# A one-layer token tower on one core: centred embeddings moved to GpSimd, stores as 256 KB runs, no warm-up products

### Which function is being tuned?

```python
h = level_emb[levels(token_ids)] * 0.15                    # 64 x 128 tokens, 32 levels, 256 channels
h = h + attention(layernorm(h), Wq, Wkv, Wproj, bproj)     # 16 heads, values rounded to 1/16
logits = layernorm(h) @ gate_w.T + gate_b                  # 8 experts, the best 2 kept
h = h + sum_e softmax(kept logits)[e] * (layernorm(h) @ expert_w[e] + expert_b[e])
```

### What was edited?

The embeddings are centred on GpSimd (`embc`), the projection's bias on ScalarE ahead of the block (`bpc`), and GpSimd adds them to `hbc`; before, ScalarE centred their sum `hb` inside the block. The products on `hb` stand behind the first expert half instead of at the block's start. The four warm-up products are gone. The rounds of half 0 stand between the two contraction halves of an expert product. A round takes even tokens in one half of a bank and odd tokens in the other, so a partition of `stage` holds two neighbouring tokens, 2 KB in a row in DRAM. In the front some instructions change places, and `start` and `end` become one tile `span`.

```diff
 # SyncE
-    sp.dma_start(out[b0:b0 + 2].rearrange("b n c -> n b c"), stage[:, b0:b0 + 2, :])\
-        .then_inc(stored, 16)
+    sp.dma_start(out[b0:b0 + 2].rearrange("b (p h) c -> (b p) (h c)", h=2),
+                 stage[:, b0:b0 + 2, :].rearrange("p b c -> p (b c)")).then_inc(stored, 16)
 # GpSimd
+    pool.wait_ge(emb_in, 16)
+    p.tensor_scalar(embc[:, :], emb_s[:, :], mv1[:, 0:1], SCALE_EMB, ALU.subtract, ALU.mult).then_inc(embc_ready, 1)
+    pool.wait_ge(embc_ready, 1)
+    pool.wait_ge(bpc_ready, 1)
+    p.tensor_tensor(hbc[:, :], embc[:, :], bpc[:, :], ALU.add).then_inc(hbc_ready, 1)
 # ScalarE
-    to_int8("v")
     act.wait_ge(s_ps, 1)
...
     a.activation(sb16[:, :, :], s8[:, :, :], ACT.Copy).then_inc(s16_ready, 1)
+    to_int8("v")
+    act.wait_ge(bp_in, 16)
+    a.activation(bp_copy[:, :], bp[:, :], ACT.Copy, scale=-1 / C, accum_out=bp_mean[:, :]).then_inc(bp_mean_ready, 1)
+    act.wait_ge(bp_mean_ready, 1)
+    a.activation(bpc[:, :], bp[:, :], ACT.Identity, bias=bp_mean[:, :]).then_inc(bpc_ready, 1)
...
-    act.wait_ge(hb_ready, 1)
-    a.activation(hb_copy[:, :], hb[:, :], ACT.Copy, scale=-1 / C, accum_out=hb_mean[:, :])\
-        .then_inc(hb_mean_ready, 1)
-    act.wait_ge(hb_mean_ready, 1)
-    a.activation(hbc[:, :], hb[:, :], ACT.Identity, bias=hb_mean[:, :]).then_inc(hbc_ready, 1)
 # TensorE
-    ins = mm(x_bank(t, r, i)[:, half * C:(half + 1) * C], pick[q, t, 2 * r + half, :],
-             res[q, t, :], start=True, stop=True)
+    tokens = pick[q, t, 2 * r:2 * r + 2, :].rearrange("s b (p h) -> s h (b p)", h=2)[:, half, :]
+    ins = mm(x_bank(t, r, i)[:, half * C:(half + 1) * C], tokens, res[q, t, :], start=True, stop=True)
...
-    embedded(0)
-    if first: (products for ps_v)
     embedded_down(0)
     if first:
-        warm(WARM[0], 4)
+        (products for ps_v)
     heads_down(0)
     values(0)
     if first:
         pe.wait_ge(flag_ready, 1)
         mm(ps_deep, ...)
-        warm(WARM[1], 5)
     project_down(0)
+    experts(0, 0, k0)
+    embedded(0)
     project(0)
-    experts(0, 0, k0)
     heads_down(1)
     experts(0, 0, k1)
     logits(0)
+    embedded(1)
     experts(0, 1, k0)
     values(1)
-    embedded(1)
...
     experts(1, 0, k0)
     expand(0, 0)
     experts(1, 0, k1)
-    experts(1, 1)
+    experts(1, 1, k0)
     expand(0, 1)
+    experts(1, 1, k1)
     gates(1)
-    experts(1, 2)
+    experts(1, 2, k0)
     expand(0, 2)
+    experts(1, 2, k1)
```

More of the change, by code:

```diff
@@ L74, in layer_kernel @@
         lev_p = sb("lev_p", [128, 1])
-        turn = sb("turn", [B, 1])
         last = sb("last", [B, 1])
+        turn = sb("turn", [B, 2])
         col = sb("col", [128, 128])
@@ L113, in layer_kernel @@
         lev_max = sb("lev_max", [B, 1])
-        used = sb("used", [B, 128], BF16)
+        used = sb("used", [B, 1], BF16)
         off = sb("off", [B, 1])
-        start = sb("start", [B, 1])
-        end = sb("end", [B, 1])
-        offB = sb("offB", [B, 128], BF16)
+        span = sb("span", [B, 2])
+        off16 = sb("off16", [B, 1], BF16)
         deep_flag = sb("deep_flag", [B, 1], BF16)
@@ L146, in layer_kernel @@
         hb = sb("hb", [L, C])
-        hb_copy = sb("hb_copy", [L, C])
-        hb_mean = sb("hb_mean", [L, 1])
+        bp_copy = sb("bp_copy", [L, C])
+        bp_mean = sb("bp_mean", [L, 1])
+        bpc = sb("bpc", [L, C])
+        embc = sb("embc", [L, C])
         hbc = sb("hbc", [L, C])
@@ L198, in layer_kernel @@
         ps_cnt = bank[4][:, 0:16]
-        ps_off = bank[5][0:B, 0:128]
-        ps_end = bank[5][0:B, 128:129]
+        ps_off = bank[5][0:B, 0:2]
         ps_deep = bank[7][0:1, 128:129]
@@ L239, in layer_kernel @@
         past_ready, bsel_ready, lsel_ready = sem("past_ready"), sem("bsel_ready"), sem("lsel_ready")
-        tok_done, hi_ready, parts_ready = sem("tok_done"), sem("hi_ready"), sem("parts_ready")
+        consts_ready, tok_done, hi_ready, parts_ready = (
+            sem("consts_ready"), sem("tok_done"), sem("hi_ready"), sem("parts_ready"))
         ext_ready, den_ready, rden_ready, p16_ready, pc_ready = (
@@ L255, in layer_kernel @@
         k8_ready, q8_ready, qb_ready, v8_ready = sem("k8_ready"), sem("q8_ready"), sem("qb_ready"), sem("v8_ready")
-        offB_ready, half_ready, biased = sem("offB_ready"), sem("half_ready"), sem("biased")
+        off_ready, half_ready, biased = sem("off_ready"), sem("half_ready"), sem("biased")
         cntB_ready, cnt2_ready = sem("cntB_ready"), sem("cnt2_ready")
-        hb_mean_ready, hbc_ready = sem("hb_mean_ready"), sem("hbc_ready")
+        bp_mean_ready, bpc_ready, embc_ready, hbc_ready = (
+            sem("bp_mean_ready"), sem("bpc_ready"), sem("embc_ready"), sem("hbc_ready"))
         ex_ready, z8_ready, zq_ready, xT_ready = sem("ex_ready"), sem("z8_ready"), sem("zq_ready"), sem("xT_ready")
@@ L282, in rounds_before @@
             return n if t == 0 else n - 1
-        WARM = 2, 2
         MOVES = NT * ROUNDS * QG
@@ L290, in act_moved, with first_batch @@
             return sum(by_act(m) for m in range(n))
+        def first_batch(n):
+            t, r, i = n // (QG * ROUNDS), n // QG % ROUNDS, n % QG
+            return GB * (QG * t + i) + 2 * r
         block = ctx.enter_context(nc.Block())
@@ L316, in _ @@
                                  .broadcast_to([32, GB * N])).then_inc(levB_in[t], 16)
[L318 to L324, removed]
-                    sp.dma_start(out[b0:b0 + 2].rearrange("b n c -> n b c"), stage[:, b0:b0 + 2, :])\
-                        .then_inc(stored, 16)
[L328 to L331, removed]
+            for n in range(MOVES):
+                if by_act(n):
+                    sp.wait_ge(act_staged, act_moved(n + 1))
+                else:
+                    sp.wait_ge(dve_staged, n + 1 - act_moved(n))
+                b0 = first_batch(n)
+                sp.dma_start(out[b0:b0 + 2].rearrange("b (p h) c -> (b p) (h c)", h=2),
+                             stage[:, b0:b0 + 2, :].rearrange("p b c -> p (b c)")).then_inc(stored, 16)
             sp.wait_ge(deep_ready, 1)
@@ L336, in _ @@
                 for g in range(B // 4):
-                    sp.dma_start(out[4 * g:4 * g + 4].rearrange("b n c -> n b c"), stage[:, 4 * g:4 * g + 4, :])\
-                        .then_inc(stored, 16)
-                sp.wait_ge(stored, 16 * (MOVES + B // 4))
+                    for b0 in (4 * g, 4 * g + 2):
+                        sp.dma_start(out[b0:b0 + 2].rearrange("b (p h) c -> (b p) (h c)", h=2),
+                                     stage[:, b0:b0 + 2, :].rearrange("p b c -> p (b c)")).then_inc(stored, 16)
+                sp.wait_ge(stored, 16 * (MOVES + B // 2))
             sp.wait_ge(stored, 16 * MOVES)
@@ L352, in _ @@
             p.memset(mhalf[:, :], -0.5).then_inc(mhalf_ready, 1)
+            pool.wait_ge(consts_ready, 1)
+            p.iota(gcol[:, :, :], pattern=[[-GB * int(FAR), NG], [1, GS]], base=0, channel_multiplier=int(FAR),
+                   allow_small_or_imprecise_dtypes=True).then_inc(gcol_ready, 1)
+            pool.wait_ge(tok_done, 1)
             p.iota(lev_table[:, :, :, :], pattern=[[0, 1], [1, L], [0, 16]], base=0, channel_multiplier=0,
                    allow_small_or_imprecise_dtypes=True).then_inc(table_ready, 1)
-            p.iota(gcol[:, :, :], pattern=[[-GB * int(FAR), NG], [1, GS]], base=0, channel_multiplier=int(FAR),
-                   allow_small_or_imprecise_dtypes=True).then_inc(gcol_ready, 1)
             pool.wait_ge(ones_ready, 1)
-            pool.wait_ge(tok_done, 1)
             o = ones[0:B, 0:B]
@@ L364, in _ @@
                                 channel_multiplier=-1).then_inc(below_half, 1)
+            pool.wait_ge(mhalf_ready, 1)
+            pool.wait_ge(ve1_ready, 1)
+            p.tensor_tensor(rs1[:, :], ve1[:, :], mhalf[0:L, :], ALU.pow).then_inc(rs1_ready, 1)
             for i, m in enumerate((below, upto)):
@@ L368, in _ @@
                                 channel_multiplier=1).then_inc(below_ready, 1)
-            pool.wait_ge(mhalf_ready, 1)
-            pool.wait_ge(ve1_ready, 1)
-            p.tensor_tensor(rs1[:, :], ve1[:, :], mhalf[0:L, :], ALU.pow).then_inc(rs1_ready, 1)
             p.iota(scol[:, :, :], pattern=[[0, NG], [1, GS]], base=0, channel_multiplier=0,
                    allow_small_or_imprecise_dtypes=True).then_inc(scol_ready, 1)
+            pool.wait_ge(emb_in, 16)
[3 more added lines that the diff above has]
+            p.tensor_tensor(hbc[:, :], embc[:, :], bpc[:, :], ALU.add).then_inc(hbc_ready, 1)
             def one_block(blk):
@@ L479, in move @@
                             act.wait_ge(o_ps, n + 1)
-                            b0 = GB * (QG * t + i) + 2 * r
+                            b0 = first_batch(n)
                             a.activation(stage[:, b0:b0 + 2, :].rearrange("p b c -> p (b c)"), x_bank(t, r, i),
@@ L535, in _ @@
             v.tensor_scalar(ident[:, :], col[:, :], part_f[:, 0:1], None, ALU.is_equal).then_inc(ident_ready, 1)
```

(88 more changed lines are left out.)

### Where does the old version spend its time?

How to read it: one execution, slowest core, us unless ns; L and a number is a source line. 1 busy time by engine, 2 the same in 40 slices (tenths; PEclk the granted TensorE clock), 3 DMA queues, 4 the chain that set the end, 5 groups by cost and what they waited for, 6 DMA issues and landing times.

```text
span 66.4 us, 981 instructions
## 1 busy us (share of the span) xinstructions
PE 39.8 (60%) x286; PEld 21.7 (33%) x286; DVE 41.1 (62%) x139; ACT 24.9 (38%) x60; POOL 6.1 (9%) x20
## 2 busy tenths in 40 slices
PE   0000648480879999999998999999798600000000
PEld 0000445310634944383464436463554400000000
DVE  3996999895029865897729896757969950000000
ACT  0729373949124360503100704663597830000000
POOL 5669000000000040002100000000000000000000
PEclk9999999999999999999999999999999999755555
DMA  0598799612440000000000059799989999998990
GB/s 0 190 368 175 175 363 385 274 52 68 136 112 0 0 0 10 0 0 0 0 0 0 0 184 340 273 339 338 338 276 345 347 341 336 311 339 302 326 345 24
DMA packets 10809, 12.30 MB, mean 185 GB/s; under 512 B 1192, under 2 KB 9520, under 8 KB 10800
## 3 DMA queue, kind: packets, MB, share of 16 engines
q1 hardware_dynamic: 10608, 11.90, 53.5%
q10 hardware_dynamic: 192, 0.30, 1.3%
HBM read 3.79 MB, written 8.40 MB: 184 GB/s over the span
## 4 chain that ended last, share of the span: by engine, by line
PE 54%; DVE 12%; ACT 5%; issue 5%; POOL 3%; DVEq 1%; POOLq 0%
PE ps L1015 22%; PE ps L1035 12%; DVE stage L780 3%; PE ps L838 3%; PE ps L936 3%; PE ps L915 3%; PE ps L973 2%; ACT ex L428 2%; PE ps L1001 2%; DVE part_f L533 2%; PE ps L969 1%; ACT wp_b L438 1%; DVE onehot L584 1%; POOL upto L367 1%; PE ps L988 1%
## 5 line engine op out<-in xcount | busy, mean ns | idle before, releaser
L1015 PE MATMUL ps<-ews,xT 128*128 128x512 f32 x32 | 16.2, 615 | 0.0
L481 ACT ACTIVATE stage<-ps 128x512 f32<-128x512 f32 x19 | 10.1, 596 | 6.8 <-PE ps L1035 6.8
L780 DVE COPY stage<-ps 128x512 f32<-128x512 f32 x13 | 8.5, 686 | 2.4 <-PE ps L1035 2.3
L1035 PE MATMUL ps<-res,pick 32*128 32x256 f32 x128 | 9.2, 399 | 1.0 <-issue 0.6
L1035 PEld LDWEIGHTS ps<-res,pick 32*128 32x128 f32 x128 | 6.0, 184 | 5.7 <-ACT stage L481 3.1
L758 DVE SCALAR_TENSOR_TENSOR acc<-ps,gate_x,acc 128x256 f32<-128x256 f32 x12 | 5.2, 478 | 2.5 <-PE ps L1015 2.5
L1015 PEld LDWEIGHTS ps<-ews,xT 128*128 128x128 f32 x32 | 5.4, 196 | 4.1 <-issue 3.7
L843 PE MATMUL ps<-ident,lev 64*128 64x64 bf16 x1 | 0.2, 208 | 7.0 <-DVE lev L569 7.0
L380 POOL TENSOR_TENSOR rs<-ve,mhalf 128x1 f32<-128x1 f32 x2 | 1.3, 640 | 23.9 <-DVE ve L697 23.9
L936 PE MATMUL ps<-selF,hbc 32*128 32x128 f32 x8 | 1.9, 376 | 2.2 <-ACT hbc L444 2.2
L473 ACT ACTIVATE exg<-lgm 128x8 f32<-128x8 f32 x2 | 0.4, 209 | 6.3 <-DVE lgm L722 6.3
(11 more groups left out here) (159 smaller groups left out, 69.4 us busy)
## 6 DMA issues: line engine op xcount, KB each, us to landing
out<-stage SPq DMA_DIRECT2D x32, 256.0 KB, 3.3
ews<-in_ew SPq DMA_DIRECT2D x4, 512.0 KB, 7.4
levB<-lev_dram SPq DMA_DIRECT2D x8, 64.0 KB, 2.0
wq_f<-in_wqT ACTq DMA_DIRECT2D x1, 256.0 KB, 2.7
wk_f<-in_wkT SPq DMA_DIRECT2D x1, 256.0 KB, 3.2
wv_f<-in_wvT SPq DMA_DIRECT2D x1, 256.0 KB, 3.3
wp_f<-in_wpT SPq DMA_DIRECT2D x1, 256.0 KB, 3.3
emb_s<-in_emb ACTq DMA_DIRECT2D x1, 32.0 KB, 1.6
```

The lines of the kernel that those rows point to most:

```text
L481: a.activation(stage[:, b0:b0 + 2, :].rearrange("p b c -> p (b c)"), x_bank(t, r, i), ACT.Copy).then_inc(act_staged, 1)
L780: v.tensor_copy(at, x_bank(t, r, i)).then_inc(dve_staged, 1)
L1015: ins = mm(bank[Y_BANK[s]], xT[:, t, k, :], ews[:, n, k, :], start=(k == 0), stop=(k == KC - 1))
L1035: ins = mm(x_bank(t, r, i)[:, half * C:(half + 1) * C], pick[q, t, 2 * r + half, :], res[q, t, :], start=True, stop=True)
```

### How fast was the old version?

| | |
|---|---|
| time, median of 3 | 68.47 us (68.21 to 68.73) |
| profiled execution | 68.14 us, span 66.4 us |
| TensorE busy (PE) | 39.8 us, 60% |
| VectorE busy (DVE) | 41.1 us, 62% |
| ScalarE busy (ACT) | 24.9 us, 38% |
| GpSimd busy (POOL) | 6.1 us, 9% |
| warm-up products, L838 | x4, 2.1 us busy |
| products on hb, L915 | x4, 1.9 us busy |
| first store issued | 37.6 us |
| last matmul group begins | 51.50 us |
| HBM written | 8.40 MB |
| packets under 2 KB | 9520 of 10809 |

### What did the forecast say?

One chain, through TensorE from about 21 us, bounds the kernel up to the first store (37.6 us), then the stores do. 68.5 - 1.8 (earlier first store) - 2.0 (faster stores) = 64.7 us, range 62.6 to 66.8.

### Did it help?

Faster: a run takes 2.5% less time than it did.

| | before | changed |
|---|---|---|
| time, median of 10 | 68.28 us (67.69 to 69.03) | 68.36 us (66.29 to 72.90) |
| ratio of the compared runs | | 0.975, 95% interval 0.97 to 0.98 |
| profiled execution | 68.14 us, span 66.4 us | 68.36 us, span 66.6 us |
| first store issued | 37.58 us | 37.60 us |

The ratio compares, for each kernel, only the executions within 1.5% of its fastest (six of the fourteen on record for the changed kernel) and says 2.5%, or 1.7 us, faster, while the median over all ten shows no gain and the profiled execution (68.36 us) is one of the longer ones, whose first store comes no earlier than before.

A forecast was written before the change was run, and what follows sets the result against it.

The forecast's parts named there:

- The stores, forecast 2.0 us: From the first store to the end: pieces doubled from 1 to 2 KB would take about 2 us less.
- 8.39 MB at the new rate: All stored data at some 365 GB/s instead of 333: 23.0 us in place of 25.2.
- the first four rounds are paced by TensorE: At the start of the stores: the first four rounds still come at TensorE's pace; no separate size given.
- The front, forecast 1.8 us: Up to the first store: 3.8 us of gains less 2 us for the clock, so about 1.8 us earlier.
- the earlier copy of the probabilities: Before the projection: the first probabilities' copy follows the projection weights at about 15.9 instead of 19.26, 3.4 us earlier.
- the second pair of warm-up products: In the front: dropping this pair was claimed to be worth another 1.0 us.
- The clock, charged with 2 us: From the projection on: without warm-up work, products run longer at TensorE's half clock, costing 2 us.
- the products on `hb` that were moved into this stretch: Behind the first expert half: the products on the uncentred embeddings, moved there, give back 0.6 us.
- stores that keep their rate: Side case for the stores: their rate does not rise, and the time is 66.5 us.
- an early clock and 390 GB/s: Side case: the clock rises as early as before and the stores reach 390, giving 62 us.
- The way to slower that was named: Through the expert products: clock stays at 1.2 GHz, first store some 8 us later, end near 72 us.

### Why the gain was half of what was predicted

The forecast was 64.7 us: 1.8 us from an earlier first store and 2.0 us from faster stores. By the ratio of the compared runs, 0.975, the change brings 1.7 us of 68.28. **The main cause of the missing half is that the part of the kernel from the first store to the end did not get shorter (28.8 us before, 29.0 after): what the 2 KB stores gained there, about 1.4 us, the new places of the rounds took away again, about 1.5 us.** So the step that failed is the one that took 2.0 us off this part for the stores, and beside it the forecast had no term for the new places. In the profiled execution of the changed kernel the front gained nothing either, because TensorE's products kept the durations of 1.2 GHz until 25.39 us, where those of the kernel before had left them at 23.11; over all its executions the median is 68.36 us, no gain at all.

The combinations of stores and places separate the two. All times are from the profiles, one execution each; the phase is the end of the span less the first store, the round is the first of half 1, counted from the first store, and the rest is what remains from that round to the end.

| kernel | stores | places | first store | round after | rest | phase |
|---|---|---|---|---|---|---|
| before | 1 KB | old | 37.58 | 10.04 | 18.8 | 28.8 |
| before, no warm-up products | 1 KB | old | 37.77 | 10.04 | 19.0 | 29.0 |
| before, new stores alone | 2 KB | old | 38.67 | 10.05 | 17.4 | 27.4 |
| changed, places put back | 2 KB | old | 42.67 | 10.05 | 18.1 | 28.1 |
| changed, warm-up products and places put back | 2 KB | old | 35.69 | 10.06 | 17.5 | 27.5 |
| changed, stores put back | 1 KB | new | 35.45 | 12.44 | 18.0 | 30.4 |
| changed | 2 KB | new | 37.60 | 12.46 | 16.5 | 29.0 |
| changed, warm-up products put back | 2 KB | new | 35.06 | 12.45 | 16.6 | 29.0 |

Old to new places costs 1.4 to 1.6 us of the phase with 1 KB stores, and with 2 KB stores 1.5 to 1.6 us, or 0.9 against the execution whose first store came at 42.67. 1 KB to 2 KB gains 1.4 us in the new places and 1.4 or 1.3 in the old ones, again less (0.7) against that execution; why its rest is 0.6 us longer than that of the other two is not shown.

- **The stores, forecast 2.0 us.** The rate rose by more than was thought: full stretches move 364 to 393 GB/s in place of 331 to 351, where 365 was forecast. But the step "8.39 MB at the new rate", 23.0 us in place of 25.2, was too large for what the rate bought: the kernel before with the new stores alone gained 1.4 us in that phase and 1.4% in time (ratio 0.986). The table shows why. The way to half 1's first round takes 10.04 us with the old stores and 10.05 with the new ones, because TensorE's order sets it; the whole gain lies in the rest, 17.4 us for 18.8. The forecast had said itself that the first four rounds are paced by TensorE, but priced the faster rate on all the data; nor was the phase ever one of full stretches, since it lasts 28.8 us before and not 25.2.
- **The places of the rounds, no term.** The prediction did not ask what the new order does at the border to half 1. There the last half of the last expert product now follows the last round of half 0, and VectorE can combine only after it. Half 1's first round starts 2.4 us later after the first store: the last round of half 0 comes 0.3 us later, the half product behind it takes 1.06 us, and TensorE then waits 1.48 us where it waited 0.40. The DMA engines stand idle for half of two microseconds meanwhile, and the rest then takes 0.8 to 1.0 us less, so that some 1.5 us remain lost. Nothing is won earlier that would pay for it: the second round starts 1.84 us after the first store in the changed kernel (39.44) and 2.16 us before (39.74), but the fourth at 8.84 and 8.56 us (46.44 and 46.14).
- **The front, forecast 1.8 us.** That was nearly the size where the clock rose early, but by two errors that nearly cancel: with the same front, and 1 KB stores, the first store came at 35.45 us, 2.1 us earlier. No profile shows one of the compared executions of the changed kernel; their spans of 64.4 to 65.1 us less the phase of 29.0 put their first store at 35.4 to 36.1 us, an estimate. The first error: the projection starts 3.7 us earlier (17.62 for 21.35), where 4.4 us were forecast, 3.4 from the earlier copy of the probabilities and 1.0 from the second pair of warm-up products. The copy comes 3.6 us earlier (15.66 for 19.26). GpSimd's centred embeddings are indeed ready at 12.2 us; but the copy does not follow the projection weights, as was forecast, which ScalarE finished at 15.35. It follows products that waited 1.09 us for VectorE's probabilities, and that these come at nearly the same moment is luck. The second pair was worth 0.1 us and not 1.0: it had overlapped ScalarE's two conversions, and without it TensorE waits 0.83 us for them. Taking both pairs out of the kernel before, which removes 1.9 us of products, brought the projection 1.0 us forward and made the kernel 0.6 us slower (ratio 1.0095).
- **The clock, charged with 2 us.** This is the second error: the sign was right, the size is not one number. In the profiled changed kernel the products kept their long durations until 25.39 us, and the whole 3.7 us were lost: from the projection to the first round it takes 18.2 us (17.62 to 35.84) instead of 14.5 (21.35 to 35.82). Of that, 0.6 us are the products on `hb` that were moved into this stretch, at their short duration, as forecast; the other 3.1 us go to the clock, 1.9 of them in the first two expert pairs. Where the full clock (2.4 GHz, read from the products' short durations) came at 20.82 us, with the old stores put back, 1.6 us of the 3.7 were lost, the same 0.6 and 1.0 for the clock. Whether the missing warm-up products are to blame stays open: put back into the changed kernel they gave the same ratio, 0.975, and of eight executions with the new front and warm-up products one took 71.96 us, of 29 without them eight took more than 71 us, too few to tell. In the kernel before, taking them out left all ten executions between 67.88 and 69.52 us.

The sum by these parts, where the clock rose early, is -2.1 (first store) -1.4 (stores) +1.6 (places) = -1.9 us, against 1.7 measured. With the places put back, the changed kernel took 65.09 us (median of 5, 64.91 to 72.73), which is about what was forecast for the change as it stood; with the warm-up products as well it took 64.94 to 71.96 us in four executions.

Two of the forecast's side sums do not follow from its terms: with stores that keep their rate it comes to 68.5 - 1.8 = 66.7 us and not 66.5, and with an early clock and 390 GB/s to about 61 and not 62.

The way to slower that was named, a clock that stays at 1.2 GHz through the expert products and a time near 72 us, was not that of the compared runs, but it exists: with the places put back, the profiled execution kept the long durations up to 35.6 us, had its first store at 42.67 and took 72.73 us.

### What carries over to other kernels?

When a producer feeds a drain that sets the end, price a faster drain on the stretches in which work is already waiting for it, and look separately at the border where the next batch of work begins. Putting output work "between halves" of the next product moves the second half, and everything that depends on it, behind that output: check what the last dependent step waits for. A count from the first store to the first piece of the next batch shows this even where the times of whole runs scatter: here it was 10.04 to 10.06 us in five profiles with the old places and 12.44 to 12.46 in three with the new ones. A filler that seems to lie on the chain may stand in another engine's wait, and then taking it out shortens nothing.

### What did the runs show of the hardware?

TensorE's full clock comes at different times in executions whose products up to there are the same. With the changed front and no warm-up products it came at 20.82 us in one profile, at 25.39 in another and only at about 35.6 in a third, after the same row of products from about 17.6 us on without a pause; the front of the kernel before reached it at 23.11 us, and at 25.24 us in the execution with the new stores. Each such delay is carried into the first store: 35.45, 37.60 and 42.67 us, and 37.58 against 38.67. What decides the moment is not shown by any of these runs. The Trainium skill, "TensorE: Matmul & The Clock Gate", section "Wait — 56ns, not 53.3ns?", gives 106.7 ns for 128 columns at 1.2 GHz and 55.6 ns at 2.4 GHz; the trace agrees, with four such products in 0.43 and in 0.22 us. The column of the granted clock reads 1.00 in both stretches, so in these traces the durations of equal products tell the two levels apart where that column does not.

The stores' rate depends on the length of their pieces: 331 to 351 GB/s with 1 KB, 364 to 393 with 2 KB, in stretches of 2 us in which the DMA engines were occupied throughout.
